# Softmax weights also written to PSUM, and read there by VectorE's value products, in a graph-attention and mixture-of-experts kernel

## What was changed

ScalarE takes the exponential once more for the whole pair and writes it to PSUM, to 128 columns of the bank of the maxima, ahead of the two exponentials that go to `kv` as before. VectorE's value products wait for this one and read the weights in PSUM. TensorE's sums, which still read the weights in `kv`, wait for ScalarE's two writes there themselves.

```diff
         EF_BANK, EP_BANK, Q_BANK, MAX_BANK, SEG_BANK = 0, 1, 2, 6, 7
+        weight_ps = bank(MAX_BANK)[:, 2 * P + 4 * H:2 * P + 4 * H + XC].rearrange("p (u j h) -> p u j h", u=2, j=CH)
...
+        exp_ps = sem("exp_ps")
...
                 def exps(k, r):
                     act.wait_ge(sub_done, k + 1)
+                    nc.scalar.activation(weight_ps[:, :, :, :].rearrange("p u j h -> p u h j"),
+                                         S[:, r, :].rearrange("p (u h j) -> p u h j", u=2, h=H), ACT.Exp, scale=SCALE).then_inc(exp_ps, 1)
                     for u in range(2):
                         nc.scalar.activation(kv[2 * r + u][:, :, D:ACC].rearrange("p j h -> p h j"),
                                              S[:, r, u * CH * H:(u + 1) * CH * H].rearrange("p (h j) -> p h j", h=H), ACT.Exp, scale=SCALE).then_inc(exp_done, 1)
...
                 def node_sums(k, u, r):
                     c = 2 * k + u
+                    pe.wait_ge(exp_done, c + 1)
                     pe.wait_ge(pv_done, c + 1)
...
                 def weigh_values(k, u, r):
-                    rows = kv[2 * r + u]
-                    values = rows[:, :, 0:D].rearrange("p j (h d) -> p j h d", h=H)
-                    dve.wait_ge(exp_done, 2 * k + u + 1)
-                    nc.vector.tensor_tensor(values, values, rows[:, :, D:ACC].unsqueeze(3).to_broadcast([P, CH, H, DH]), ALU.mult).then_inc(pv_done, 1)
+                    values = kv[2 * r + u][:, :, 0:D].rearrange("p j (h d) -> p j h d", h=H)
+                    dve.wait_ge(exp_ps, k + 1)
+                    nc.vector.tensor_tensor(values, values, weight_ps[:, u, :, :].unsqueeze(3).to_broadcast([P, CH, H, DH]), ALU.mult).then_inc(pv_done, 1)
```

## The program it belongs to

```python
q = (xn @ Wq + bq).reshape(n, H, DH)          # H = 8, DH = 32
k = (xn @ Wk + bk).reshape(n, H, DH)
v = (xn @ Wv + bv).reshape(n, H, DH)
ep = ef @ We + be
scores = einsum('ehd,ehd->eh', q[dst], k[src] + ep[:, None, :]) * scale * ew[:, None]
m = segment_max(scores, dst, n)
ex = exp(scores - m[dst])
s = segment_sum(ex, dst, n)
attn = ex / s[dst]
out = segment_sum(attn[:, :, None] * v[src], dst, n).reshape(n, D) @ Wo + bo
```

## Baseline

| | before |
|---|---|
| median of 3 runs | 2489.35 us (2486.43 to 2491.79) |
| profiled execution: time; span | 2490.43 us; 2488.7 us |
| mean granted TensorE clock | 0.932 |
| busy: PE, DVE, ACT, POOL | 2064.0, 1755.3, 1110.5, 1318.4 us |
| gather issues, L732, POOL, x816 | 953.0 us busy, 1168 ns each; 244.1 us idle before them, until "issue" |
| value products, L1496, DVE, x102 | 232.9 us busy, 2284 ns each |
| key additions, L1447, DVE, x102 | 232.9 us busy, 2284 ns each |
| weights, L875, ACT, from 1000 to 1200 us, x16 | 3.6 us busy, 303 ns each |
| from 1000 to 1200 us, busy | PE 169.19, DVE 180.97, ACT 135.32, POOL 159.15 us of 200 |
| DMA, same stretch | share 0.81, 246 GB/s |

### Its profile

The page is one execution under the profiler, slowest core; times in us unless marked ns, Lnnn a source line. Parts: engine busy times, 40 slices in busy tenths (PEclk is TensorE's granted clock), DMA queues, the critical chain, the costliest instruction groups (busy, mean ns, idle before and its releaser), DMA issues.

```text
span 2488.7 us, 35603 instructions
## 1 busy us (share of the span) xinstructions
PE 2064.0 (83%) x9433; PEld 1653.1 (66%) x9433; DVE 1755.3 (71%) x3142; ACT 1110.5 (45%) x2065; POOL 1318.4 (53%) x1126
## 2 busy tenths in 40 slices
PE   4886788888888888888888839999999839999994
PEld 2555677666666666666766626666666638888884
DVE  5774889999899898998989924655665544444442
ACT  0002767767667676676676612222222203333331
POOL 1114777777787777777777600222222324444443
PEclk8997989999999999999899969999999959999997
DMA  5666888887887888888888651222222134444445
GB/s 188 209 199 217 256 248 248 250 248 241 250 246 243 247 244 248 248 243 248 242 248 250 190 190 35 81 83 76 86 84 68 45 98 68 70 75 71 73 73 137
DMA packets 243603, 427.18 MB, mean 172 GB/s; under 512 B 45167, under 2 KB 151560, under 8 KB 243129
## 3 DMA queue, kind: packets, MB, share of 16 engines
q0 software_dynamic: 86496, 241.66, 34.4%
q1 hardware_dynamic: 148696, 169.81, 22.2%
q10 hardware_dynamic: 8321, 14.63, 1.7%
HBM read 346.04 MB, written 86.34 MB: 174 GB/s over the span
## 4 chain that ended last, share of the span: by engine, by line
PE 40%; POOL 24%; issue 19%; DVE 9%; DMA 3%; ACT 2%; ACTq 1%; SPq 0%; POOLq 0%; DVEq 0%
POOL arena L732 23%; PE ps L1194 8%; PE ps L1204 8%; PE ps L1166 7%; PE ps L1141 7%; PE ps L1094 3%; DMA arena<-kv_rows,epk 3%; PE ps L1151 2%; DVE arena L1496 2%; DVE S L1460 2%; DVE arena L1456 2%; ACT hots L923 2%; PE ps L961 1%; PE ps L1062 1%; PE ps L1159 1%
## 5 line engine op out<-in xcount | busy, mean ns | idle before, releaser
L732 POOL DMA_INDIRECT arena<-kv_rows,epk x816 | 953.0, 1168 | 266.9 <-issue 244.1
L1094 PE MATMUL ps<-arena,hots 128*128 128x264 f32 x1632 | 433.2, 424 | 116.2 <-DVE arena L1496 115.1
L1094 PEld LDWEIGHTS ps<-arena,hots 128*128 128x128 f32 x1632 | 334.8, 210 | 190.4 <-DVE arena L1496 127.3
L1062 PE MATMUL ps<-q_win,hots 128*128 128x256 f32 x1632 | 404.7, 404 | 0.6 <-DVE arena L1456 0.3
L1062 PEld LDWEIGHTS ps<-q_win,hots 128*128 128x128 f32 x1632 | 320.8, 202 | 55.7 <-issue 4.3
L692 POOL TENSOR_TENSOR rs<-ve,half 128x3 f32<-128x3 f32 (+2 forms) x60 | 54.1, 901 | 534.3 <-DVE ve L1569 365.4
L768 POOL DMA_INDIRECT sum_rows<-arena,to_node x112 | 192.5, 1719 | 253.7 <-DVE arena L1754 197.9
L1447 DVE TENSOR_TENSOR arena<-arena,ps 128x2048 f32<-128x2048 f32 x102 | 232.9, 2284 | 81.7 <-DMA arena<-kv_rows,epk 81.7
L866 ACT ACTIVATE far_e<-iota,negrel 128x128 bf16<-128x128 f32 x816 | 248.6, 387 | 0.0
L1456 DVE TENSOR_TENSOR arena<-arena,ps 128x1024 f32<-128x1024 f32 x204 | 239.7, 1216 | 0.3 <-PE ps L1062 0.2
L1460 DVE TENSOR_REDUCE S<-arena 128x64 f32<-128x2048 f32 x102 | 233.0, 2284 | 1.8
(11 more groups left out here) (211 smaller groups left out, 2727.6 us busy)
## 6 DMA issues: line engine op xcount, KB each, us to landing
efb<-in_edge_attr SPq DMA_DIRECT2D x102, 256.0 KB, 4.2
dst_row<-dst SPq DMA_DIRECT2D x102, 256.0 KB, 4.1
arena<-xs_rows SPq DMA_DIRECT2D x56, 260.0 KB, 3.3
acc_rows<-osb SPq DMA_DIRECT2D x102, 132.0 KB, 3.5
arena<-kv_rows,epk POOLq DMA_INDIRECT x816, 4.0
q_win<-q_rows SPq DMA_DIRECT2D x102, 128.0 KB, 2.5
kv_rows<-early SPq DMA_DIRECT2D x49, 256.0 KB, 2.2
arena<-in_L_ffn_W ACTq DMA_DIRECT2D x16, 512.0 KB, 10.4
```

The source lines that it names most:

```text
L732: pool.indirect_dma_start(kv[2 * r + u][:, j, :], None, kv_rows[:, :], bass.IndirectOffsetOnAxis(ap=epk[:, r, u, j, 0:1].bitcast(i32), axi ...
L1062: last = nc.tensor.matmul(bank(Q_BANK + 2 * n, 2)[:, j * D:(j + 1) * D], hot_n[u][:, n * (CH // 2) + j, :], q_win[:, u, :], start=True, st ...
L1094: last = nc.tensor.matmul(bank(SEG_BANK)[:, 0:ACC], hot_e[u][:, j, :], kv[2 * r + u][:, j, 0:ACC], start=j == 0, stop=j == CH - 1)
```

## On the chip

New time over old: 0.9767, so faster.

The kernel with the change takes 2430.89 us (median of 4 runs, 2430.44 to 2432.83) against 2489.52 us for the one before (4 runs): a ratio of 0.9767, 95% interval 0.975 to 0.9784, or 58.6 us less. The span of the profiled execution fell from 2488.7 to 2428.7 us.

What follows compares the result with a forecast made beforehand. The prediction took GpSimd, held up by VectorE's second SBUF read, to bound the attention pass at 23.5 us a pair. Row waits of 1.38 us less 0.38 us for queries gave 1.0 us a pair, 49 us: 2440 us, from 2415 to 2468.

Steps and rivals of the forecast that it cites:

- GpSimd is the bound before, and VectorE's wait for rows is the sign of it: Attention pass: GpSimd never rests, 23.5 us a pair; VectorE, nearly as full, waits 81.7 us for gathered rows.
- The product keeps its 2.28 us with a PSUM operand: VectorE's value product: stays at 2.28 us, since the key addition of the same size takes 2.29 us with a PSUM operand.
- The way to the other side: Value products a quarter longer from PSUM, 0.57 us each: 58 us cost against 49 us gain, about 2498 us; slower 0.07.
- ScalarE's extra exponential is off the path: ScalarE's added exponential in the attention pass lies under a 2.28 us score reduction, so it adds no time.
- GpSimd is freed of 3.8 us a pair: GpSimd's gather issues: two products a pair cost 2 x 1.89 = 3.8 us; without it about 19.7 us a pair.
- The hold of 1.89 us: Gather issue beside a value product with both operands in SBUF: 2.84 us, against 0.95 us beside the key addition.
- VectorE becomes the bound: Attention pass after the change: GpSimd needs about 19.7 us a pair, so VectorE bounds it.
- All of VectorE's wait for rows but its longest piece, 67.7 us, can be won back: VectorE's row waits without the 14.0 us pipeline fill: 67.7 us over 49, 1.38 us a pair, before the query loss.
- About 0.38 us a pair is lost again to a wait for TensorE's queries: VectorE's second multiply needing the first queries: up to 0.76 us becomes waiting for TensorE; half is taken, 0.38 us a pair.
- The half: Share taken of the up to 0.76 us query wait, which arises when 16 matmuls take 5.40 us, not 3.67 us.
- The forecast gain: Attention pass: 1.38 - 0.38 = 1.0 us a pair, 49 us in all; chance of faster 0.88.

## Afterwards

### Why the prediction was right, and which terms were off

The main cause, shown: before, a value product of VectorE (2.28 us, both inputs in SBUF) held up the gather issue that GpSimd began while it ran; such an issue took mostly 2.84 us (1.95 to 3.07) instead of 0.95. In 98 of the 102 products an issue began, and each of these ended 0.82 to 0.83 us after its product. GpSimd bounded the pass over the edges (51 pairs of chunks), so this was on the path. With the weights in PSUM none of the 133 issues that begin in a product takes more than 0.96 us, all 816 issues take 786.1 us instead of 953.0, VectorE no longer waits for rows once the pipeline is full, and the kernel takes 2430.89 us instead of 2489.52. With the second copy of the weights put in an SBUF tensor of its own, everything else as in the change, the kernel took 2491.78 us and the issues 949.5 us.

The Trainium skill's page "SBUF — State Buffer", section "Who interferes with whom", says that "A DVE instruction with two SBUF inputs contends with a GpSimd instruction that reads SBUF", and that one with at most one SBUF input, outside its 2-port performance modes, does not. The traces agree for gather issues, which take their row indices from an SBUF tensor: 2.84 us beside the product with two SBUF inputs, 0.95 us beside the product with one and beside the key addition, whose second input always lay in PSUM.

- *GpSimd is the bound before, and VectorE's wait for rows is the sign of it.* Right. With half of VectorE's key additions left out, the kernel before took 2488.54 us: 108.5 us less VectorE work turned into 99.2 us more waiting.
- *The product keeps its 2.28 us with a PSUM operand.* Right: 2279 ns against 2284. The way to the other side, a weight repeated 32 times out of PSUM making the product a quarter longer, did not happen.
- *ScalarE's extra exponential is off the path.* Right: with the write kept and the product reading SBUF again, the kernel took 2491.89 us, ratio 1.0 to before.
- *GpSimd is freed of 3.8 us a pair.* Somewhat high: 166.9 us over 51 pairs is 3.3 us. The hold of 1.89 us was read from one issue, which began 0.26 us into its product, and taken for all 102 products. The later an issue begins, the shorter it is held (the shortest issue took 1.95 us in all): the 98 holds sum to 175.6 us, 1.79 us each. The other 8.7 us came back in issues beside other instructions, most of it beside VectorE's short scans. This did not matter for the time, since GpSimd after, (786.1 + 241.9) / 51 = 20.2 us a pair, lies below VectorE (about 22.3 us a pair by the products' starts).
- *VectorE becomes the bound.* Right: with half of VectorE's key additions left out the kernel after took 2332.25 us (one run), a gain of 98.6 us where the kernel before gained nothing clear of the noise.
- *All of VectorE's wait for rows but its longest piece, 67.7 us, can be won back.* Slightly high: 5.3 us of it lay before the first product as well, as the pipeline fills. From the first product on it was 62.4 us, and all of that is gone.
- *About 0.38 us a pair is lost again to a wait for TensorE's queries*, the matmuls that spread the queries to the edges. This term was mis-sized, and it is the main reason why the forecast of 2440 us came out 9 us high. The wait is real, and its size was right (up to 0.76 us forecast, 0.76 us measured on the average), but it came only 8 times, 6.1 us in all, 0.12 us a pair. The prediction took half of 0.76 us for every pair, as if half of the pairs had slow first queries (16 matmuls in about 5.4 us instead of 3.7); 10 of 51 had them. The half was a guess: in the trace of the kernel before it was 9 of 51.

The wait for the queries is read from the timeline after, in two slots (the pass takes one slot for each pair) that follow each other:

```profile
1104.81 5.40 PE L1066 MATMUL ps<-q_win,hots 128*128 128x256 f32 x16
...
1110.25 1.22 DVE L1461 TENSOR_TENSOR arena<-arena,ps 128x1024 f32<-128x1024 f32 x1 [0.60 <-PE ps L1066]
...
1127.95 3.72 PE L1066 MATMUL ps<-q_win,hots 128*128 128x256 f32 x16
...
1131.33 2.35 DVE L1461 TENSOR_TENSOR arena<-arena,ps 128x1024 f32<-128x1024 f32 x2
```

and from the granted clock in the same two stretches (each line: the stretch, its length, the busy time of PE, PEld, DVE, ACT and POOL with counts, then the granted clock, the DMA share and GB/s):

```profile
1104.80:1110.00 5.20, 5.20 (x17) 4.23 (x17) 4.71 (x6) 3.61 (x10) 3.94 (x5) 0.67 0.87 278
1127.95:1131.60 3.65, 3.65 (x19) 3.13 (x18) 3.51 (x6) 3.62 (x11) 2.88 (x3) 1.00 0.91 289
```

Where the clock was granted in full (1.00, the level of 2.4 GHz) the 16 matmuls took 3.72 us and VectorE did not wait. Where it was 0.67 on average, so partly at 1.2 GHz, they took 5.40 us and VectorE waited 0.60 us. Why the clock fell in one of the two slots was not tried.

The sum, from the traces, between the start of the first product and that of the last: VectorE's wait for rows fell by 62.4 us (62.4 to 0); its waits for queries grew by 5.9 us (0.2 to 6.1) and short gaps ahead of the key additions by 2.4 us; the wait of its first scan for the scores fell by 0.4 us (9.0 to 8.6); its busy time fell by 4.2 us (1078.9 to 1074.6). That is 62.4 - 5.9 - 2.4 + 0.4 + 4.2 = 58.7 us, the whole difference of this stretch (1177.9 to 1119.2 us).

The forecast gain was 49 us, 67.7 less 18.6. Against it the queries took 12.7 us less than the 18.6 us of the forecast (0.38 us for each of 49 pairs), the wait for rows had 5.3 us less to give, and the three small terms, which the forecast did not have, add 2.2 us. So the forecast lies as close as it does in part because its errors have different signs.

### What to carry to other kernels

When GpSimd issues gathers without rest, look at what VectorE runs beside the long issues: an instruction with both inputs in SBUF cost GpSimd most of its own length here (1.79 of 2.28 us on the average), and moving one input to PSUM freed GpSimd at no cost to VectorE (2279 ns against 2284). Find out first which engine is the bound, for example by cutting work of one engine that holds nobody up: leaving out half of VectorE's key additions was worth nothing clear of the noise before this change and 98.6 us after it. After such a change the next bound can be close (here VectorE, 96% busy from 600 to 800 us), so the gain is near the wait that it ends (62.4 us here), not the whole time freed on the held engine (166.9 us). Before a share such as one half goes into a forecast, count it over the whole trace.

### What the runs showed of the hardware that was not expected

The hold fell on one engine only, and only on issues that began while the VectorE instruction ran. In the kernel before all 102 products took between 2279 and 2293 ns, while the gather issues ranged from 942 to 3069 ns. There, 28 products began while a gather issue was under way: those issues took 942 to 949 ns, those products 2280 to 2284 ns, with no idle time of VectorE ahead of them.

After the change the longest issue takes 1318 ns. What is left of the hold shows beside short instructions with two SBUF inputs: 46 of the 47 issues of over 1.05 us began in one of two scans whose inputs both lie in SBUF (0.42 and 0.68 us), and ended 0.75 to 0.76 us after it. The kernel before has the same beside the scan of 0.68 us, where issues took up to 1385 ns; of the 27 issues that began in the scan just ahead of it, as long (0.67 us) but with one input in PSUM, none took more than 957 ns. One issue that ran into the scan with two SBUF inputs, in the timeline of the kernel before:

```profile
1107.18 0.68 DVE L1480 TENSOR_TENSOR_SCAN G<-cut,G 16x256 f32<-16x256 f32 x1
1107.27 1.34 POOL L732 DMA_INDIRECT arena<-kv_rows,epk  x1 [0.30 <-issue]
```

TensorE's granted clock was 1.00 (the level of 2.4 GHz) from 600 to 800 us in the kernel after with half the key additions left out, where TensorE was busy 179.09 of 200 us; it was 0.96 with all of them, at 171.97 us.
